# Fanning step sizes and driven inputs out to sixteen states by DMA from device memory, with the B rows kept in PSUM

### Which function is being tuned?

```python
dt  = softplus(x_ssm[..., -1:] * dt_w[:, 0] + dt_b)      # (T, 512)
B_p = x_ssm[..., :16];  C_p = x_ssm[..., 16:32]          # (T, 16)
A   = -exp(A_log)                                        # (512, 16)
def step(h, inp):                                        # h: (512, 16)
    dA  = exp(dt_t[..., None] * A)
    h   = dA * h + (dt_t * u_t)[..., None] * B_t[:, None, :]
    y_t = sum(h * C_t[:, None, :], axis=-1) + D_param * u_t
    return h, y_t
```

### What was edited?

- Step sizes `v` and driven inputs `du` of a chunk are stored to two arrays in device memory (`steps_d`, `driven_d`). For each group two DMAs read 8 rows of 2 KB there, each 16 times, into 128 partitions: 256 KB each. Both are issued by SP, in the order of the groups, on the queue that carries all DMAs.
- `decay` has eight buffers (before six) and is loaded with step sizes; ScalarE takes the exponential in place, SBUF to SBUF. `driven` has six buffers; `drive` multiplies it by the rows of B, which stay in two banks of PSUM, and writes one of two other banks. `drive` of group K+1 is put ahead of `scan` of K.
- The matmuls of `fill`, the matrix `pick`, and the roundings `dt_hi`, `dt_lo`, `du_hi`, `du_lo` on ScalarE and GpSimd are gone.
- The preparation of the next chunk has a PSUM bank of its own (`PRE`) and lies in earlier slots; the MLP's slots are evenly spaced. The last chunk's MLP, behind the scans, has two pairs of banks in place of three. `x_norm` shares `taps` in place of `hid`, `featT` has two buffers.

```diff
-    DECAYS = 6
+    DECAYS = 8
+    DRIVEN = 6
     HELD = 3
-    DT, U, Y, WORK = 0, 2, 5, 6
+    HISTORY_SLOTS = (6, 10, 13, 17)
+    TAP_SLOTS = (7, 8, 9, 11, 12, 13, 14, 15, 16, 18, 19, 20)
+    ADD_SLOTS = (8, 9, 10, 12, 13, 14, 15, 16, 17, 19, 20, 21)
+    GATE_SLOTS = (23, 24, 31, 32, 39, 40, 47, 48)
+    UP_SLOTS = (27, 28, 35, 36, 43, 44, 51, 52)
+    LIN_SLOTS = (28, 29, 36, 37, 44, 45, 52, 53)
+    DRIVE, B_ROWS, PRE, Y, WORK = 0, 2, 4, 5, 6
+    steps_d = nc.dram_tensor("step_sizes", (E, T), F32).ap()
+    driven_d = nc.dram_tensor("driven_inputs", (E, T), F32).ap()
...
 # SP
+                def store_steps(k):
+                    sp.wait_ge(s_dt, k + 1)
+                    sp.dma_start(rows_of(steps_d)[:, :, k * CHUNK:(k + 1) * CHUNK], v[:]).then_inc(s_dtd, 16)
+
+                def store_driven(S):
+                    k, s = S // EK, S % EK
+                    sp.wait_ge(s_du, S + 1)
+                    sp.dma_start(rows_of(driven_d)[:, s, k * CHUNK:(k + 1) * CHUNK], du[:, S % 2, :]).then_inc(s_dud[s], 16)
+
+                def load_rows(src, dst, K):
+                    k, s, i, j = K // GROUPS_A, K % GROUPS_A // PER_SLICE, K % PER_SLICE // 4, K % 4
+                    first = s * P + 32 * j + GROUP * i
+                    channels = src[first:first + GROUP, k * CHUNK:(k + 1) * CHUNK].rearrange("d (o t) -> d o t", o=1).broadcast_to([GROUP, N, CHUNK])
+                    return sp.dma_start(dst, channels)
+
+                def load_steps(K):
+                    if K % GROUPS_A == 0:
+                        sp.wait_ge(s_dtd, 16 * (K // GROUPS_A + 1))
+                    if K >= DECAYS:
+                        sp.wait_ge(s_scan, K - DECAYS + 1)
+                    load_rows(steps_d, decay[:, K % DECAYS, :], K).then_inc(s_dtr[K % DECAYS], 16)
+
+                def load_driven(K):
+                    if K % PER_SLICE == 0:
+                        sp.wait_ge(s_dud[K % GROUPS_A // PER_SLICE], 16 * (K // GROUPS_A + 1))
+                    if K >= DRIVEN:
+                        sp.wait_ge(s_drive, K - DRIVEN + 1)
+                    load_rows(driven_d, driven[:, K % DRIVEN, :], K).then_inc(s_ur[K % DRIVEN], 16)
+
+                store_steps(0)
+                for s in range(EK):
+                    store_driven(s)
+                for K in range(ALL):
+                    k, at = K // GROUPS_A, K % GROUPS_A
+                    if k + 1 < CHUNKS and at == 48:
+                        store_steps(k + 1)
+                    if k + 1 < CHUNKS and at in (50, 52, 54, 56):
+                        store_driven((k + 1) * EK + (at - 50) // 2)
+                    load_steps(K)
+                    load_driven(K)
...
 # GpSimd
                 def step_times_u(S):
                     c, s = S // EK, S % EK
                     pool.wait_ge(s_dt, c + 1)
-                    pool.wait_ge(s_uhi, S)
-                    pool.wait_ge(s_ulo, S)
                     pool.wait_ge(s_xc, (c + 1) * EK)
-                    pool.tensor_tensor(du[:], v[:, s, :], xc[:, c % 2, s, :], ALU.mult).then_inc(s_du, 1)
...
                     if S >= 2:
+                        pool.wait_ge(s_dud[(S - 2) % EK], 16 * ((S - 2) // EK + 1))
+                    pool.tensor_tensor(du[:, S % 2, :], v[:, s, :], xc[:, c % 2, s, :], ALU.mult).then_inc(s_du, 1)
...
 # ScalarE
                 def make_decay(K):
-                    act.wait_ge(s_dtf, K + 1)
-                    if K >= DECAYS:
-                        act.wait_ge(s_scan, K - DECAYS + 1)
-                    act.activation(decay[:, K % DECAYS, :], banks[:, DT + K % 2, :], ACT.Exp, scale=a_rep[:, column(K)]).then_inc(s_exp, 1)
+                    act.wait_ge(s_dtr[K % DECAYS], 16 * (K // DECAYS + 1))
+                    act.activation(decay[:, K % DECAYS, :], decay[:, K % DECAYS, :], ACT.Exp, scale=a_rep[:, column(K)]).then_inc(s_exp, 1)
...
 # VectorE
                 def drive(K):
-                    dve.wait_ge(s_uf, K + 1)
                     c = K // GROUPS_A
+                    dve.wait_ge(s_ur[K % DRIVEN], 16 * (K // DRIVEN + 1))
                     if K % GROUPS_A == 0:
                         dve.wait_ge(s_B, c + 1)
-                    dve.tensor_tensor(banks[:, U + K % 3, :], banks[:, U + K % 3, :], b_rep[:, c % 2, :], ALU.mult).then_inc(s_drive, 1)
+                    if K >= 2:
+                        dve.wait_ge(s_scan, K - 1)
+                    dve.tensor_tensor(banks[:, DRIVE + K % 2, :], driven[:, K % DRIVEN, :], banks[:, B_ROWS + c % 2, :], ALU.mult).then_inc(s_drive, 1)
...
-                        drive(K)
+                        if K == 0:
+                            drive(K)
+                        if K + 1 < ALL:
+                            drive(K + 1)
                         scan(K)
...
 # TensorE
-                        fill(K + AHEAD, K + 2)
                         if u % 4 == 0 and K // 4 >= 2:
                             sum_states(K // 4 - 2)
+                        if pre:
+                            if u in (1, 3):
...
+                            if u in (5, 9, 12, 16):
...
+                            if u == 29:
...
+                                spread(0, B_ROWS + (c + 1) % 2)
+                                spread(1, PRE)
...
                 for j in range(HK):
-                    if j >= 3:
-                        pe.wait_ge(s_gate, k * HK + j - 2)
-                    up(j, 2 * (j % 3), w1T, s_gp)
-                    if j >= 3:
-                        pe.wait_ge(s_hid, k * HK + j - 2)
-                    up(j, 2 * (j % 3) + 1, w3T, s_lp)
+                    if j >= 2:
+                        pe.wait_ge(s_gate, k * HK + j - 1)
+                    up(j, 2 * (j % 2), w1T, s_gp)
+                    if j >= 2:
+                        pe.wait_ge(s_hid, k * HK + j - 1)
+                    up(j, 2 * (j % 2) + 1, w3T, s_lp)
```

More of the change, by code:

```diff
@@ L110, in state_space_and_mlp @@
         v = sb("v", [P, EK, CHUNK])
[L111 to L115, removed]
+        du = sb("du", [P, 2, CHUNK])
         rows_hi = sb("rows_hi", [P, CHUNK], F32R)
         rows_lo = sb("rows_lo", [P, CHUNK], F32R)
-        b_rep = sb("b_rep", [P, 2, CHUNK])
         c_rep = sb("c_rep", [P, 2, CHUNK])
         decay = sb("decay", [P, DECAYS, CHUNK])
+        driven = sb("driven", [P, DRIVEN, CHUNK])
         h = sb("h", [P, HELD, 4, CHUNK])
@@ L146, in state_space_and_mlp @@
-        s_dtf = sem("dt_filled"); s_exp = sem("decay"); s_uf = sem("u_filled"); s_drive = sem("drive"); s_scan = sem("scan"); s_keep_h = sem("h_last"); s_gated = sem("gated")
-        s_skip = sem("skip"); s_ysum = sem("ysum"); s_yz = sem("yz"); s_op = sem("op"); s_res = sem("res"); s_st = sem("st"); s_mv = sem("mv"); s_pool = sem("pool_norm")
+        s_xp = sem("xp"); s_rows = sem("rows_hi_lo"); s_repp = sem("rep_part"); s_B = sem("B"); s_C = sem("C"); s_v = sem("v"); s_soft = sem("soft"); s_dt = sem("dt")
@@ L148, in state_space_and_mlp @@
+        s_du = sem("du"); s_dtd = sem("dt_stored"); s_dud = [sem(f"du_stored{s}") for s in range(EK)]
+        s_dtr = [sem(f"dt_rows{n}") for n in range(DECAYS)]; s_ur = [sem(f"u_rows{n}") for n in range(DRIVEN)]; s_exp = sem("decay"); s_drive = sem("drive"); s_scan = sem("scan"); s_keep_h = sem("h_last"); s_gated = sem("gated")
+        s_skip = sem("skip"); s_ysum = sem("ysum"); s_yz = sem("yz"); s_op = sem("op"); s_res = sem("res"); s_mv = sem("mv");
         s_ln = sem("ln"); s_x1 = sem("x1"); s_x1T = sem("x1T"); s_x1f = sem("x1f"); s_gp = sem("gate_part"); s_gate = sem("gate"); s_lp = sem("lin_part"); s_hid = sem("hid")
@@ L230, in root @@
                         pool.wait_ge(s_keep, k)
[L231 to L236, removed]
+                    pool.tensor_scalar(var[:], mv[:, :, 1], LN_EPS, None, ALU.add).then_inc(s_ln, 1)
+                    pool.wait_ge(s_ln, n * 4 + 1)
+                    pool.tensor_tensor(rstd[:], var[:], half[:, 0:CT], ALU.pow).then_inc(s_ln, 1)
+                    pool.wait_ge(s_ln, n * 4 + 2)
+                    pool.tensor_tensor(shift[:], mv[:, :, 0], rstd[:], ALU.mult).then_inc(s_ln, 1)
+                    pool.wait_ge(s_ln, n * 4 + 3)
                     pool.tensor_scalar(shift[:], shift[:], -1.0, None, ALU.mult).then_inc(s_ln, 1)
@@ L246, in _ @@
                         add_tap(0, e, tap)
-                step_times_u(0)
-                rest_of_dt(0)
-                rest_of_du(0)
+                for s in range(EK):
+                    step_times_u(s)
                 def turn(c):
+                    pre = c + 1 < CHUNKS
                     for u in range(64):
@@ L254, in turn @@
                             gate_pair(c * 32 + u // 2)
[L255 to L266, removed]
+                        if pre and u in (41, 43, 45, 47):
+                            step_times_u((c + 1) * EK + (u - 41) // 2)
+                        if pre and u in ADD_SLOTS:
+                            n = ADD_SLOTS.index(u)
                             add_tap(c + 1, n // 3, n % 3)
```

(215 more changed lines are left out.)

184 lines of the change are left out of this document (53 added, 131 removed).

### What did one profiled run look like?

The page is one execution under the profiler, slowest core; times in us unless marked ns, Lnnn a source line. Parts: engine busy times, 40 slices in busy tenths (PEclk is TensorE's granted clock), DMA queues, the critical chain, the costliest instruction groups (busy, mean ns, idle before and its releaser), DMA issues. The chain is left out here.

```text
span 1836.3 us, 22789 instructions
## 1 busy us (share of the span) xinstructions
PE 1504.8 (82%) x8025; PEld 833.6 (45%) x8025; DVE 1053.8 (57%) x1520; ACT 812.4 (44%) x1135; POOL 611.6 (33%) x479
## 2 busy tenths in 40 slices
PE   3477787888888878977389998999917999999997
PEld 1122232234323522445343534343316888888786
DVE  3477886777677778622836272642455444444345
ACT  4556545653656344321058575767702222222221
POOL 4269566645764555402000000000004222322223
PEclk8576577989788977888799998999958999999998
DMA  4000000000000000000000000000001000000001
GB/s 154 0 1 1 0 1 1 1 1 1 1 1 0 1 1 1 1 1 19 0 2 1 2 1 4 1 2 2 2 30 63 28 28 27 27 26 1 1 0 46
DMA packets 14977, 21.86 MB, mean 12 GB/s; under 512 B 2417, under 2 KB 11505, under 8 KB 14865
## 3 DMA queue, kind: packets, MB, share of 16 engines
q1 hardware_dynamic: 14864, 20.42, 3.3%
HBM read 17.93 MB, written 2.49 MB: 11 GB/s over the span
## 5 line engine op out<-in xcount | busy, mean ns | idle before, releaser
L532 DVE TENSOR_TENSOR_SCAN h<-decay,h_last,banks 128x512 f32<-128x512 f32 x256 | 327.6, 1280 | 31.3 <-ACT decay L286 1.4
L1077 ACT ACTIVATE probs<-banks 128x1024 f32<-128x1024 f32 (+3 forms) x320 | 268.9, 894 | 151.0 <-PE banks L1398 98.9
L194 POOL TENSOR_TENSOR h<-h,c_rep 128x1024 f32<-128x1024 f32 x128 | 301.9, 2358 | 90.8 <-DVE h L532 83.2
L286 ACT ACTIVATE decay<-banks,a_rep 128x512 f32<-128x512 f32 x256 | 173.3, 687 | 316.1 <-PE banks L695 315.5
L1593 POOL TENSOR_TENSOR h_lo<-e_hid,h_hi 128x512 fp32r<-128x512 f32 x96 | 124.3, 1295 | 300.6 <-ACT h_hi L1617 300.6
L695 PE MATMUL banks<-dt_hi,pick 32*128 32x512 f32 x256 | 133.5, 588 | 88.6 <-DVE h L532 35.7
L1609 ACT ACTIVATE silu<-banks 128x512 f32<-128x512 f32 x96 | 57.4, 598 | 332.8 <-PE banks L1727 332.8
L522 DVE TENSOR_TENSOR banks<-banks,b_rep 128x512 f32<-128x512 f32 x256 | 174.2, 681 | 52.7 <-PE banks L701 52.4
L1647 DVE TENSOR_TENSOR gu<-silu,banks 128x512 f32<-128x512 f32 x96 | 66.0, 688 | 226.9 <-PE banks L1734 226.9
L1395 PE MATMUL banks<-qT,kT 128*128 128x512 bf16 (+3 forms) x640 | 167.7, 360 | 33.7 <-issue 20.1
L695 PEld LDWEIGHTS banks<-dt_hi,pick 32*128 32x128 f32 x256 | 50.1, 216 | 257.7 <-issue 156.4
(11 more groups left out here) (241 smaller groups left out, 2839.4 us busy)
## 6 DMA issues: line engine op xcount, KB each, us to landing
gu_raw<-in_gu_wT_dram SPq DMA_DIRECT2D x8, 768.0 KB, 4.5
down_raw<-in_down_wT_dram SPq DMA_DIRECT2D x8, 384.0 KB, 5.0
x_tok<-in_x_dram SPq DMA_DIRECT2D x4, 512.0 KB, 7.7
out_dram<-x_tok SPq DMA_DIRECT2D x4, 512.0 KB, 3.0
in_wT<-in_in_wT_dram SPq DMA_DIRECT2D x1, 1024.0 KB, 5.8
h<-in_w2T_dram SPq DMA_DIRECT2D x1, 1024.0 KB, 7.2
w1T<-in_w1T_dram SPq DMA_DIRECT2D x1, 1024.0 KB, 9.8
w3T<-in_w3T_dram SPq DMA_DIRECT2D x1, 1024.0 KB, 10.9
```

What stands on the lines that cost most here:

```text
L194: pool.tensor_tensor(h[:, Q % HELD, j:j + 2, :], h[:, Q % HELD, j:j + 2, :], c_rep[:, c % 2:c % 2 + 1, :].broadcast_to([P, 2, CHUNK]), ALU ...
L286: act.activation(decay[:, K % DECAYS, :], banks[:, DT + K % 2, :], ACT.Exp, scale=a_rep[:, column(K)]).then_inc(s_exp, 1)
L532: dve.tensor_tensor_scan(h[:, Q % HELD, j, :], decay[:, K % DECAYS, :], banks[:, U + K % 3, :], h_last[:, column(K)], ALU.mult, ALU.add).t ...
L1077: act.activation(probs[:, u % RING, 2 * hp:2 * hp + 2, off:], banks[:, 2 * (w % 2):2 * (w % 2) + 2, off:], ACT.Exp).then_inc(s_exp, 1)
```

### How fast was the old version?

| | |
|---|---|
| median of 3 runs | 1841.87 us |
| the profiled execution, its own time | 1838.45 us |
| its span in the profile | 1836.3 us |
| PE / DVE / ACT / POOL busy | 1504.8 / 1053.8 / 812.4 / 611.6 us |
| first scan starts / last scan starts | 79.3 us / 776.2 us |
| mean granted TensorE clock over the span | 0.867 |

### What happened to the run time?

The edit cost 5.8% of the run time.

The changed kernel takes 1947.29 us (median of 4 runs, 1944.19 to 1952.88), before 1841.25 us (median of 4): a ratio of 1.0583, 95% interval 1.0551 to 1.0614. It is slower by 106 us, where 1754 us was forecast.

| us | before | after | difference |
|---|---|---|---|
| up to the first scan | 79.3 | 91.2 | +11.9 |
| first scan to last scan | 696.9 | 795.7 | +98.8 |
| behind the start of the last scan | 1060.1 | 1055.5 | -4.6 |

What follows compares the result with a forecast made beforehand. VectorE was taken to bound the stretch between first and last scan, with copies fitting under its 2.0 us a group. 1842 us, less 97 for the groups, plus 9 for start and last MLP, gave 1754 us, range 1715 to 1805.

Steps and rivals of the forecast that it cites:

- the rate of the copies: Between the scans: 512 KB of DMA a group at the first loads' 348 GB/s takes about 1.5 us.
- The rival: Between scans, repeated 2 KB reads issued on one queue run at half of 348 GB/s: about 1920 us, chance 0.10.
- the gain on the other engines: First to last scan: VectorE's waits shrink from 133 to 35 us, groups take about 600 us, 97 us less.
- The start: Before the first scan: store of steps, four driven slices through two buffers, first load; about 7 us more.
- The last MLP with two pairs of banks in place of three: Behind the scans: two bank pairs instead of three cost about 2 us more.
- six to eight buffers hide a landing: Group loads between the scans: the buffers give over 10 us to hide a copy's landing.

### Why was the prediction wrong?

**Outcome.** 1754 us was forecast with a range of 1715 to 1805, on the ground that DMA would bring a group's rows in 1.5 us, under VectorE's 2.0 us. The kernel took 1947 us. The main cause: each load has a source of 8 rows, and such a load runs on 8 of the 16 DMA engines; 7 to 9 packets are on the way for 92% of 100 us between the scans. The 256 packets of 2 KB that a group needs give each of the 8 engines 32, and 32 times the median of 84 ns is 2.7 us a group, more than VectorE's 2.0 us. The number that shows it: with every row stored twice, the same loads written as 16 rows took 1754.7 us and written as 8 rows 1869.8 us, 16 and 8 packets on the way. That pair also differs in the distance of the rows read, 8 and 16 KB; with it at 16 KB in both, 16 rows took 1741.1 us and 8 rows 1869.8 us.

**A second cause, about as large on 8 engines.** The rows of one load lie 8 KB apart in device memory. With rows 16 KB apart and nothing else changed the kernel took 1847.8 us, 100 us less than the changed kernel. With 8 packets on the way as before, those over 200 ns fell from 234 to 20 in 100 us, and the mean packet from 94.9 to 86.5 ns. 32 times 94.9 ns is 3.04 us a group, against 3.1 us measured. The distance between the two arrays, which grew with that of the rows, gave no gain by itself: with a spare array put between them and rows still 8 KB apart it took 1957.6 us. That the spare array moved them is assumed, since the traces show no addresses. Why 8 KB is bad is not shown. With both repaired the kernel took 1741.1 us, 206 us less than the changed kernel. Of these, 100 us come with the rows' distance alone and the other 107 us with 16 rows to a load on top of it.

**The step that failed: the rate of the copies.** The prediction took the 348 GB/s of the first loads for the copies. These loads spread over all engines (share 1.10, 16 packets the commonest number); they are other shapes. The profile of the changed kernel has a share of 0.51 and 173 GB/s in 300:400 us, half of 348: the rate of an engine about held, the number of engines was wrong. The shape was there to be read in the diff, `broadcast_to([GROUP, N, CHUNK])` with `GROUP = 8`. The Trainium skill's page "DMA: Bandwidth & Descriptors", section "Why a DMA increments its semaphore by 16 and not by 1", states that a DMA uses the largest number of engines up to 16 that divides the outermost dimension of both its sides; this case's traces agree, 8 on the way with 8 rows and 16 with 16.

**The rival was named with the right size and too small a chance.** It said that at half of 348 GB/s a group takes 3.0 us, the groups 768 us and the kernel about 1920 us; measured 3.1 us, 796 us and 1947 us. It was given 0.10, and its reasons were slow repeated reads and the issue on one queue. The issue isn't it, although SP was busy issuing for 734 of the 796 us: with 16 rows to a load the same number of issues gave 1754.7 us, at 0.51 us in place of 1.20 to 1.33 us for one. With only the driven inputs read from 16 rows (1820.3 us), the unchanged load of the step sizes was issued in 0.60 us. That reads of one row are repeated wasn't tested apart from the rest (with 16 rows each is read 8 times and not 16); on 8 engines with rows 16 KB apart the mean packet, with 16 reads of every row, was 86.5 ns, close to the 84 ns median.

**What held: the gain on the other engines.** VectorE's wait of 46.4 us for TensorE's copies of the driven inputs is gone in every version. Of 133 us of VectorE's waits for other engines the prediction kept 35, for 600 us from first to last scan. With 16 rows to a load it was 604 us, and 588 us with the rows apart; 564 us had been worked out for no wait at all. The clock granted to TensorE was lower while VectorE was held up, 0.75 of full speed in 300:400 us against 0.84 there with 16 rows to a load. TensorE wasn't the limit even so: VectorE waited 46.6 us for its MLP products (38.3 before, 23.8 with 16 rows to a load) and 207.7 us for copies.

**Terms that were off.** The start cost 11.9 us and not 7: the stores of the first chunk and the landing of the first rows take longer than was put down, and the first exponential waits 13.0 us for its rows. The last MLP with two pairs of banks in place of three cost nothing where 2 us was forecast: one product of the MLP follows another after 3.43 us in both kernels, VectorE waiting 2.74 us for TensorE each time, and all that lies behind the last scan is 4.6 us shorter.

**Buffers give no bandwidth.** The prediction said that six to eight buffers hide a landing for over 10 us. They hide a late one; where a group's copies take 3.1 us and its use 2.0 us, they run empty, and VectorE waited for driven inputs on 170 of 256 groups.

### What carries over to other kernels?

Before a stream of DMAs is costed by a rate seen elsewhere in the trace, compare the shapes: a DMA whose outermost dimension is 8 got half of the engines here, and a share near 0.5 with an even GB/s was its mark. An issuing engine that is busy without a gap isn't thereby the limit: here its issues were long where the engines behind it were full. A fan-out by DMA wants 16 rows outermost in its source where 8 would do for the data (here by storing each row twice, which cost less than it gave), and the spacing of its rows in device memory is worth one trial. When a copy replaces work of an engine, divide bytes a step by the rate of the engines that it really uses, and set it against the step of the engine that consumes it.

### What did the runs show of the hardware?

- Loads of 8 rows moved 173 GB/s with rows 8 KB apart and 203 GB/s with rows 16 KB apart, at a share of 0.51 and 0.54 (300:400 us; 197 GB/s in 250:380 us of the second, where no store runs). The Trainium skill's page "DMA: Bandwidth & Descriptors", section "Latency and other measured facts", lists a slowdown of copies at row distances of large powers of two, from 2 MiB on, and calls aliasing of memory channels an inference; here a power of two as small as 8 KB was the slow one and twice that the fast one, and what does it is open.
- 16 engines didn't give twice the rate of 8: 222 to 233 GB/s in stretches without stores, at a share of 0.83 to 0.89. The mean packet was 121 ns in place of 94.9 with rows 8 KB apart, and 112 in place of 86.5 with rows 16 KB apart. Part of the missing rate is demand, since a load was then issued 0.03 us after its buffer came free in the median; the longer packets are not. With every load on 16 engines the copies are thus close to VectorE's need again, 512 KB in 2.3 to 2.4 us a group being about 220 to 230 GB/s.
- The time that SP spends on issuing one load isn't fixed: 1.20 and 1.33 us in the median where 8 engines were always busy, 0.51 us where 16 shared the work. The same 8-row load was issued in 0.60 us once the other half of the loads came from 16 rows. A long issue thus went with full engines behind it.
